# First values by halves of the columns of Wv, with Wv in eight parts

## What was changed

Part p of Wv is now 128 partitions by 1024 values; the host reorders Wv so that parts 0 to 3 hold the first 512 columns, each for 256 of Wv's rows, and parts 4 to 7 the last 512. For the first four tiles (three before) TensorE works off the first half of the columns for all tiles before the second half; the transposes of tiles 2, 3 and 4 stand between these products. Later tiles have their next tile's transposes between their two groups instead of ahead of both. Row loads 3, 4 and 5 wait for parts 1, 4 and 6; the load of row tile 6 waits for no part. Wq and Wk are issued after row tile 5 has landed, and mask, scales and bias after the last part of Wk. VectorE normalizes each of the first tiles right after its statistics.

```diff
@@ -26,7 +26,7 @@
 NF = 2 * KC
 FPT = 4
 NX = 6
-NT0 = 3
+NT0 = 4
 ORDER = [t for z in range(NT // 2) for t in (NT - 1 - z, z)]
@@ -161,7 +161,8 @@
-    groups = [("v", t, sl) for t in range(NT) for sl in range(2)]
+    groups = [("v", t, sl) for sl in range(2) for t in range(NT0)]
+    groups += [("v", t, sl) for t in range(NT0, NT) for sl in range(2)]
     groups += [("m", ac, sl) for ac in range(KC) for sl in range(2)]
     groups += [("q", c, b4) for b4 in (3, 0, 2, 1) for c in range(KC)]
@@ -176,7 +177,7 @@
     def grp_ops(kind, c, b4, kc):
         if kind == "v":
             return (xnT[:, kc * S + c * 128: kc * S + (c + 1) * 128],
-                    wvs[:, kc * D + b4 * 512: kc * D + (b4 + 1) * 512])
+                    wvs[:, (b4 * KC + kc) * 512: (b4 * KC + kc + 1) * 512])
         if kind == "m":
             return (wqTs[:, kc * D + c * 128: kc * D + (c + 1) * 128],
                     wkTs[:, kc * D + b4 * 512: kc * D + (b4 + 1) * 512])
@@ -217,13 +218,15 @@
         def sync_program(sy):
             sy.dma_start(ident[:], ident_h).then_inc(sem["d_ident"], 16)
             for t in range(NT):
-                if 3 <= t <= 6:
-                    sy.wait_ge(sem[f"d_wv{t - 3}"], 16)
+                if t in (3, 4, 5):
+                    sy.wait_ge(sem[f"d_wv{(1, 4, 6)[t - 3]}"], 16)
                 if t >= NX:
                     sy.wait_ge(sem["s_xn"], t - NX + 1)
                 sy.dma_start(xbuf[t % NX][:], x_h[t * 128:(t + 1) * 128, :]).then_inc(
                     sem[f"d_x{t % NX}"], 16)
+            sy.wait_ge(sem["d_wk3"], 16)
             sy.dma_start(mask[:], mask_h).then_inc(sem["d_mask"], 16)
             sy.dma_start(wsb[:], wsb_h).then_inc(sem["d_wsb"], 16)
             sy.dma_start(bb[:], bb_h).then_inc(sem["d_bb"], 16)
@@ -276,8 +279,12 @@
                     w_dram[p * 256:(p + 1) * 256, :].rearrange("(c p) d -> p c d", p=128)
                 ).then_inc(sem[name], 16)
-            for p in range(4):
-                load_pair(wvs, wv_h, p, f"d_wv{p}")
+            for p in range(8):
+                g.dma_start(wvs[:, p * D:(p + 1) * D],
+                            wv_h[p * 128:(p + 1) * 128, :]).then_inc(sem[f"d_wv{p}"], 16)
+            wait_x(g, NT0 + 1)
             for p in range(4):
                 load_pair(wqTs, wqT_h, p, f"d_wq{p}")
                 load_pair(wkTs, wkT_h, p, f"d_wk{p}")
@@ -337,16 +344,12 @@
             def six_groups(g0, names):
                 for kc in range(KC):
-                    if g0 == 0 and kc == 6:
-                        transposes(3)
                     if kc % 2 == 0:
                         for name in names:
                             te.wait_ge(sem[f"{name}{kc // 2}"], 16)
                     for g in range(g0, g0 + NQB):
                         if kc == 0:
                             bank_free(g)
-                            if g0 == 0:
-                                te.wait_ge(sem["s_xnT0"], g // 2 + 1)
                         lhsT, rhs = grp_ops(*groups[g], kc)
                         ins = te.matmul(psQ(g % NQB), lhsT, rhs, start=(kc == 0),
                                         stop=(kc == KC - 1))
@@ -358,17 +361,47 @@
                 for _ in range(n):
                     te.matmul(psQ(NQB - 1)[:, 0:128], ident[:], ident[:], start=True, stop=True)
+            def first_values(sl, q, tiles):
+                te.wait_ge(sem[f"d_wv{sl * 4 + q}"], 16)
+                for t in tiles:
+                    te.wait_ge(sem["s_xnT0"], t + 1)
+                    g = sl * NT0 + t
+                    if q == 0:
+                        bank_free(g)
+                    for kc in (2 * q, 2 * q + 1):
+                        lhsT, rhs = grp_ops("v", t, sl, kc)
+                        ins = te.matmul(psQ(g % NQB), lhsT, rhs, start=(kc == 0),
+                                        stop=(kc == KC - 1))
+                    if q == 3:
+                        ins.then_inc(sem["s_grp"], 1)
             te.wait_ge(sem["d_ident"], 16)
-            idle_turns(110)
-            for t in range(NT0):
-                transposes(t)
-                idle_turns(20)
-            six_groups(0, ["d_wv"])
+            idle_turns(85)
+            transposes(0)
+            idle_turns(25)
+            transposes(1)
+            first_values(0, 0, (0, 1))
+            first_values(0, 1, (0, 1))
+            transposes(2)
+            idle_turns(12)
+            first_values(0, 0, (2,))
+            first_values(0, 1, (2,))
+            first_values(0, 2, (0, 1, 2))
+            first_values(0, 3, (0, 1, 2))
+            transposes(3)
+            for q in range(4):
+                first_values(0, q, (3,))
+            for q in range(3):
+                first_values(1, q, (0, 1, 2, 3))
+            first_values(1, 3, (0, 1))
+            transposes(4)
+            first_values(1, 3, (2, 3))
             for t in range(NT0, NT):
+                te.wait_ge(sem["s_xnT"], t + 1 - NT0)
+                group(2 * t)
                 if t + 1 < NT:
                     transposes(t + 1)
-                te.wait_ge(sem["s_xnT"], t + 1 - NT0)
-                group(2 * t)
                 group(2 * t + 1)
             six_groups(NV, ["d_wq", "d_wk"])
             for g in range(NV + NQB, NV + NM):
@@ -498,14 +531,13 @@
-            stats(0)
-            for t in range(1, NT0):
+            for t in range(NT0 + 1):
                 stats(t)
-                normalize(t - 1)
-            normalize(NT0 - 1)
-            for t in range(NT0, NT):
+                normalize(t)
+            copy_out(NT0)
+            for t in range(NT0 + 1, NT):
                 stats(t)
-                if t > NT0:
+                if t > NT0 + 1:
                     copy_out(t - 1)
                 normalize(t)
             copy_out(NT - 1)
@@ -652,8 +684,8 @@
                 s.activation(stt[:, 17:18], stt[:, 16:17], AF.Exp,
                              scale=-0.5).then_inc(sem["s_rstd"], 1)
-            def copy_values(t):
-                for g in (2 * t, 2 * t + 1):
+            def copy_values(gs):
+                for g in gs:
                     s.wait_ge(sem["s_grp"], g + 1)
                     s.copy(grp_dst(*groups[g]), psQ(g % NQB)).then_inc(sem["s_evV"], 1)
@@ -663,17 +695,18 @@
                        psBF[:].rearrange("p (q c u) -> p q c u", q=2, u=128)[:, t % 2]
                        ).then_inc(sem["s_xnT0"], 1)
-            rstd(0)
             for t in range(NT0):
-                if t + 1 < NT0:
-                    rstd(t + 1)
+                rstd(t)
                 copy_out(t)
+            copy_values(range(NT0))
             rstd(NT0)
+            copy_values(range(NT0, 2 * NT0))
             rstd(NT0 + 1)
-            for t in range(NT):
-                copy_values(t)
-                if t >= NT0 - 1 and t + 3 < NT:
+            rstd(NT0 + 2)
+            for t in range(NT0, NT):
+                copy_values((2 * t, 2 * t + 1))
+                if t + 3 < NT:
                     rstd(t + 3)
             def scale_rows(m):
@@ -773,7 +806,9 @@
     x = np.ascontiguousarray(np.asarray(L0_attn_x, dtype=np.float32))
     wkT = np.ascontiguousarray(np.asarray(L0_attn_Wk, dtype=np.float32).T)
     wqT = np.ascontiguousarray(np.asarray(L0_attn_Wq, dtype=np.float32).T)
-    wv = np.ascontiguousarray(np.asarray(L0_attn_Wv, dtype=np.float32))
+    wv = np.ascontiguousarray(np.asarray(L0_attn_Wv, dtype=np.float32).reshape(
+        4, 2, 128, 2, 512).transpose(3, 0, 2, 1, 4).reshape(D, D))
     wqt = np.ascontiguousarray(np.asarray(L0_ffn_weight_q).T)
     wsb = np.ascontiguousarray(np.broadcast_to(
         np.asarray(L0_ffn_weight_scale, dtype=np.float32)[None, :], (128, D)))
```

## The program it belongs to

```python
D = 1024
xn = (x - mean(x)) / sqrt(var(x) + 1e-5)          # over the columns of a row
K, Q, V = xn @ Wk, xn @ Wq, xn @ Wv
scores = where(causal, Q @ K.T / sqrt(D), -inf)
x = x + softmax(scores) @ V
xn = (x - mean(x)) / sqrt(var(x) + 1e-5)
x_scale = maximum(max(abs(xn), -1), 1e-6) / 127.0
x_q = clip(round(xn / x_scale), -128, 127)         # int8
x = x + (x_q @ weight_q.T) * x_scale * weight_scale + bias
```

## Baseline

| what | value |
|---|---|
| median of 3 runs | 357.67 us (357.27 to 418.76) |
| profiled execution | 356.32 us |
| its span, slowest core | 354.8 us (cores 352.1 to 354.8) |
| TensorE busy | 332.4 us (94%) |
| VectorE busy | 202.0 us (57%) |
| ScalarE busy | 112.7 us (32%) |
| GpSimd busy | 83.3 us (23%) |
| chain that ended last, by engine | TensorE 80%, DMA 10%, VectorE 4% |
| chain, loads of Wv and of rows | 7% and 2% |

### Its profile

One profiled execution on the slowest core, in us unless ns is written; L12 is line 12 of the kernel. 1 busy time (PEld: TensorE's weight loads), 2 busy tenths in 40 slices (PEclk: granted clock), 3 DMA queues, 4 the chain that ended last, 5 costly groups with the idle time before them and its releaser, 6 DMA issues.

```text
span 354.8 us, 5580 instructions; the slowest of 8 cores (352.1 to 354.8 us)
## 1 busy us (share of the span) xinstructions
PE 332.4 (94%) x1786; PEld 164.9 (46%) x1818; DVE 202.0 (57%) x368; ACT 112.7 (32%) x215; POOL 83.3 (23%) x48
## 2 busy tenths in 40 slices
PE   6798799999998999989999999999999999999684
PEld 6754355554443444444454444444444544444231
DVE  1526686740443443311245478787887878687874
ACT  1314344432000000141256333433453444343630
POOL 8100000001000000000022055253455525345552
PEclk9999999999999999999999999999999999999999
DMA  6999999902500000051053157667577664556134
GB/s 136 200 218 223 248 238 247 246 34 69 170 2 1 0 0 2 0 122 61 0 115 98 30 112 162 159 91 196 122 156 189 169 164 123 113 144 177 31 120 177
DMA packets 44668, 43.16 MB, mean 122 GB/s; under 512 B 34016, under 2 KB 34016, under 8 KB 44640
## 3 DMA queue, kind: packets, MB, share of 16 engines
q1 hardware_dynamic: 40336, 34.41, 37.1%
q0 software_dynamic: 4304, 8.39, 13.7%
HBM read 31.52 MB, written 8.39 MB: 112 GB/s over the span
## 4 chain that ended last, share of the span: by engine, by line
PE 80%; DMA 10%; DVE 4%; issue 3%; POOL 1%; ACT 1%; DVEq 0%; ACTq 0%; SPq 0%; POOLq 0%
PE psF L333 23%; PE psF L403 17%; PE psF L419 15%; PE psBF L432 14%; DMA wv_sb<-wv 7%; PE psBF L386 7%; PE psF L351 3%; DMA xbuf<-x 2%; PE psBF L317 1%; DVE xq L544 1%; DVE st L588 1%; POOL wv_sb L274 1%; DVE st L564 1%; DVE t L581 0%; DVE st L480 0%
## 5 line engine op out<-in xcount | busy, mean ns | idle before, releaser
L292 POOL TENSOR_TENSOR x1b<-x,bb_sb 128x1024 f32<-128x1024 f32 x15 | 35.3, 2351 | 167.0 <-DVE x L556 167.0
L403 PE MATMUL psF<-xnT,QT 128*128 128x512 bf16 (+3 forms) x316 | 61.2, 347 | 0.2
L419 PE MATMUL psF<-Vt,AT_sb 128*128 128x512 bf16 x263 | 60.3, 379 | 0.5
L432 PE MATMUL psBF<-wqt_sb,xqT 128*128 128x512 bf16 x238 | 54.0, 379 | 2.4 <-DVE t L581 2.3
L333 PE MATMUL psF<-wv_sb,xnT 128*128 128x512 bf16 x202 | 46.4, 379 | 0.3
L695 ACT ACTIVATE A_sb<-psF,st 128x1024 bf16<-128x1024 f32 (+7 forms) x24 | 20.5, 859 | 81.5 <-DVE st L525 80.1
L403 PEld LDWEIGHTS psF<-xnT,QT 128*128 128x128 bf16 x320 | 30.2, 98 | 30.5
L419 PEld LDWEIGHTS psF<-Vt,AT_sb 128*128 128x128 bf16 x272 | 26.0, 98 | 29.5 <-issue 0.4
L432 PEld LDWEIGHTS psBF<-wqt_sb,xqT 128*128 128x128 bf16 x240 | 23.4, 98 | 30.6 <-issue 2.8
L521 DVE TENSOR_REDUCE st<-psF 128x1 f32<-128x1024 f32 (+7 forms) x24 | 21.5, 911 | 23.2 <-PE psF L403 13.0
L299 POOL TENSOR_TENSOR outf<-t,x1b 128x1024 f32<-128x1024 f32 x13 | 30.6, 2353 | 16.2 <-DVE t L581 16.2
(11 more groups left out here) (60 smaller groups left out, 298.1 us busy)
## 6 DMA issues: line engine op xcount, KB each, us to landing
xbuf<-x SPq DMA_DIRECT2D x16, 512.0 KB, 12.9
xr<-x SPq DMA_DIRECT2D x16, 512.0 KB, 4.3
y<-outf SPq DMA_DIRECT2D x15, 512.0 KB, 3.1
wv_sb<-wv POOLq DMA_DIRECT2D x4, 512.0 KB, 16.9
wqT_sb<-wqT POOLq DMA_DIRECT2D x4, 512.0 KB, 43.6
wkT_sb<-wkT POOLq DMA_DIRECT2D x4, 512.0 KB, 49.1
wqt_sb<-wqt POOLq DMA_DIRECT2D x1, 2048.0 KB, 9.1
wsb_sb<-wsb SPq DMA_DIRECT2D x1, 512.0 KB, 18.7
```

The source lines that it names most:

```text
L292: g.tensor_add(x1b_of(h)[:], x1[h % 2][:], bb[:]).then_inc(sem["s_x1b"], 1)
L403: ins = te.matmul(psS[k][:, b:b + n], QT[:, kc * S + ti * 128: kc * S + (ti + 1) * 128], xnT[:, c0:c0 + n], start=(kc == 0), stop=(kc == K ...
L419: ins = te.matmul(psMM[:, sl * 512:(sl + 1) * 512], AT_sb[h % 2][:, jj, :], Vt[:, jj * D + sl * 512: jj * D + (sl + 1) * 512], start=(jj = ...
L432: ins = te.matmul(psFF[:, sl * 512:(sl + 1) * 512], xqT_of(j)[:, kc, :], wqt[:, kc * D + sl * 512: kc * D + (sl + 1) * 512], start=(kc == ...
```

## Measured

Slower: a run takes 1.3% more time than it did.

The changed kernel took 361.2 us (median of 5 runs, 360.67 to 362.34) against 357.27 us before; the ratio is 1.0128, with a 95% interval of 1.0108 to 1.0148. It is slower by a little over 1%. One run before, of 418.76 us, was in a slower state of the chip and is left out of the ratio (the quotient of the two medians is 1.011). In the profiled execution the span of the slowest core went from 354.8 to 360.8 us.

What follows compares the result with a forecast made beforehand. Bound first by transfers, then TensorE. With 1.3 us lost, 1.87 us off and about 0.7 us on, no gain; tile 3 about 2 us sooner moves the end about 2 us, to 355.6 us (range 352.5 to 358.2).

Steps and rivals of the forecast that it cites:

- The path: First four tiles' value products: 24 products, about 5.4 us, start near 16 us and are spent near 22.5 us, before tile 3.
- I expect tile 3 about 2 us sooner: Row tile 3's arrival in the value products: about 2 us sooner, moving the end by about 2 us.
- the prediction's sum: Value products to next stage, tile 3 unmoved: 1.3 us lost, 1.87 us wait off, about 0.7 us on; no gain.
- small parts and no Wq or Wk in the queue: Transfers ahead of row tile 3: small parts land sooner, nothing of Wq or Wk queued; reasons for about 2 us sooner.
- 40 products from tile 3 on at 0.22 us each: TensorE from tile 3 on: 40 more products take 8.8 us, after going on at about 27.7 us.
- tile 5's statistics standing behind tile 4's copy: First tiles' value products: tile 5's statistics stand behind tile 4's copy, adding about 0.7 us.
- the wait of 1.87 us which fell away: TensorE's wait for normalized rows in the value products: 1.87 us comes off, since rows go ahead of Wq and Wk.
- the case where tile 3 doesn't move: Value products, tile 3 unchanged: products go on at about 27.7 us, four tiles done near 37.1 us against 35.8 us.
- The way to the other side: Hole before tile 3 grows by 3 us, rows 4 and 5 gated on later parts; the kernel takes 359 us.

## Looking back

### Why the prediction was wrong

The forecast was 355.6 us, a small gain; the kernel took 361.2 us, ratio 1.0128 (1.0108 to 1.0148). The main cause: with only the first half of the columns to work on, three tiles give TensorE 24 products, which are spent at 24.1 us. Tile 3's row, whose load still waits for the first quarter of Wv, lands so late that its products start only at 29.34 us. On the slowest core TensorE stood for 3.40 and 1.25 us in this hole, and its clock fell to 1.2 GHz behind it. Moving 16 products of the second half into the hole took the time to 356.36 us (ratio 0.9985), with the transfers left as they were.

- **The path was found.** The prediction saw that 24 products run out before tile 3 is there, and reckoned that tile 3's products would go on at about 27.7 us if nothing moved. It saw as well that nothing would be gained in that case.
- **The step that failed: "I expect tile 3 about 2 us sooner".** The whole forecast gain hung on it: without these 2 us the prediction's sum gives 357.8 us (357.67 us, and 1.3 and 0.7 us more, and 1.87 us less). Tile 3's statistics started at 23.2 us in the mean of the cores, against 22.9 us before. The reasons given, small parts and no Wq or Wk in the queue, don't touch the gate: parts 0 and 1 together are as many bytes as the old first part, and the load starts behind them as it did. With the load gated on part 0 alone the statistics started at 20.1 us, and the kernel took 357.14 us (ratio 0.999). With Wq and Wk issued right behind Wv again it took 361.15 us: they were not what tile 3 waited for. This step alone is 2 us of a miss of 5.6 us; the next two terms have most of the rest.
- **The term that was missing: the clock behind the hole.** The sum had 40 products from tile 3 on at 0.22 us each, from rows at full clock, and nothing for a lower one. On the slowest core the granted clock was 1.00 up to 27.4 us and 0.50 from 29.3 to 33.5 us, and 36 products took 10.67 us; on three of the eight cores, where the clock held, they took 7.93 us. That is 2.7 us on the slowest core and 1.1 us in the mean of the cores (9.0 against 7.9 us). With idle products in the hole, which leave it as long as it was, the 36 took 7.9 us on every core and the kernel 359.33 us (ratio 1.0063): about half of the loss was the clock. The Trainium skill, "TensorE: Matmul & The Clock Gate", Part 1, says that the array's clock has an idle level of 1.2 GHz and a busy one of 2.4 GHz, and that activity releases it; the clocks of 0.50 and 1.00 in this trace agree.
- **A term that was too small.** For tile 5's statistics standing behind tile 4's copy the sum had 0.7 us. Measured were a wait of 1.29 us for tile 5's normalized rows and, for the copies of tiles 4 and 5, 0.19 and 0.18 us: 1.66 us in all, so that the wait of 1.87 us which fell away bought only 0.2 us. The reason given for its going, rows ahead of Wq and Wk, is not what the traces show: before, the load of row tile 6 was held back until the last part of Wv had landed (29.0 us) and then took 8.62 us, and this gate is what the change took away; with Wq and Wk issued right behind Wv again, the longest wait for tile 5's or 6's rows was 1.38 us on the slowest core.
- **The sum with the measured terms.** Four tiles were to be done at 37.1 us in the case where tile 3 doesn't move. Tile 3's statistics came 1.0 us later on the slowest core after than on the slowest core before (23.97 against 22.96 us; they are two different cores), the products took 2.7 us more for the clock, and the rest of the path some 0.5 us: 41.3 us, as the trace has it, against 35.8 us before. That is 5.5 us; less 1.87 us and with 1.66 us it makes 5.3 us, and the next stage opened 5.4 us later (89.66 against 84.25 us). Nothing behind this stage gave it back: the span of the slowest core grew by 6.0 us.
- **The way to the other side was named with too small a price.** The prediction gave 359 us for a hole 3 us longer than in its sum. It took no longer hole: its own sum has one of 5.2 us (from 22.5 to 27.7 us), and the slowest core had 5.2 us (from 24.1 to 29.34 us). With tile 3 not sooner and the lower clock, this made 361.2 us.

What the early start was worth is seen where the hole is mended. The first value products ran 4 us sooner than before, yet with useful products in the hole the next stage opened at 82.9 us in the mean of the cores, against 82.5 us before. No gain over the kernel before was measured in any run. Where the 4 us went was not taken apart by a run of its own and stays open; the trace has short waits for tiles 1 and 2 (0.82 and 0.58 us), idle products between them, the 1.66 us for tiles 4 and 5, and on five of the eight cores a clock of 0.50 in the first products.

### What to carry to other kernels

When work is split so that it can start on less data, count how many products the first share holds and put the landing of the next input beside their end: a start 4 us sooner only moved the wait here. Look at which gate that next input hangs on before expecting it sooner, since one digit in one wait (part 0 for part 1) was worth the whole loss. Price a hole in TensorE's work with the clock behind it, and keep work from the other share at hand to fill it.

### What was not expected of the hardware

The clock is not lost on all cores alike. In one execution of the changed kernel the 36 products behind the hole took 7.93 us on cores 1, 3 and 7 and 9.15 to 10.67 us on the other five (on two of these, 35 are on record). The length of the wait does not tell them apart: ahead of tile 3's transposes it was 2.00 us on core 2, where the clock fell, and 2.04 us on core 1, where it held.

What the three cores have in common is that their clock had fallen and come back shortly before. On cores 1 and 7 six of the first value products took 2.72 us, against 1.46 us on core 5, and on core 3 the 16 ahead of the hole took 4.70 us, against 3.61 us. So each of the eight cores lost the clock at least once in this stage, and cores 0 and 2 lost it twice; in the kernel before, the first 36 value products took 7.93 us on each core with full records. With Wq and Wk issued right behind Wv it was alike: the four cores with slow early products took 7.71 to 7.93 us for the 36, the other four 9.62 to 10.81 us. Why an early fall mostly goes with none behind the hole, no run here shows. A metric of the slowest core pays for the worst of the eight.
